# Bias rows by DMA, and a new order of work at the first queries and between two attentions

### What is the reference?

```python
# layer 0, for each batch element: x is 112x512, ctx is 375x512, 16 heads of 128
for a in (1, 2):                                  # two cross-attentions, one after the other
    h = layer_norm(x)
    q, k, v = h @ wq + bq, ctx @ wk + bk, ctx @ wv + bv     # 512 -> 16 * 128
    k, v = concat(k, bias_k), concat(v, bias_v)             # one more key and value per head
    x = x + softmax(q @ k.T / sqrt(128)) @ v @ wo + bo
x = x + gelu(layer_norm(x) @ w_fc1 + b_fc1) @ w_fc2 + b_fc2
# layer 1: 16 heads of 32 over [ctx, x]; its values are h @ kv_w + kv_b, and then an MLP
# layer 2: 32 heads of 16, 8 heads of keys and values; its values are ctx @ Wv + bv
# layer 3: one head over ctx
```

### What was edited?

- `wide`, its five GpSimd copies, the ten transposing matmuls (`bias_rows`, at the first N) and ScalarE's two copies into `brow` are left out. The SyncE queue instead gathers the biases out of `cols` in HBM into a DRAM tensor `bias_row`, with five transfers of 128 single elements, and then broadcasts that row to 126 partitions with one transfer; they are issued after loads 12 and 14.
- The splitting of pieces 2 and 3 of K0 moves from behind the third value tile to in front of it.
- At head 15 the output product of head 13 and the attention of head 14 stand before the key projection of head 16. A new step F does the first of the four chunks of value tile 1 of quad 4 before the last output product of the first attention; `V` then does the other three, and it now stands before the key projection of head 17.
- In heads 16 to 19 the value tiles of the next quad begin one head earlier.

```diff
@@ -91,23 +91,26 @@
         if h == H0 - 2:
             o.append(fill[0])
         if h == H0 - 1:
-            o.append(("K", n + 1) if more else fill[1])
-
-        ahead = j if quad == 0 else j - 1
+            o += [("W", n - 2), ("A", n - 1), ("K", n + 1)] if more else [fill[1]]
+
+        ahead = j if h < QH else j - 1
         if 0 <= ahead < KT and (quad + 1) % (H0 // QH):
             o.append(("V", quad + 1, ahead))
         if h < H0 - 2:
             o.append(("K", n + 2))
-        if h:
+        between = h == H0 - 1 and more
+        if h and not between:
             o.append(("A", n - 1))
         if h < H0 - 2:
             o.append(("Q", n + 2))
-        if h >= 2:
+        if h >= 2 and not between:
             o.append(("W", n - 2))
         if h == H0 - 1:
             o += [("T", n), ("W", n - 1), ("A", n)]
             if more:
-                o += [("W", n), ("LN", 1), ("K", n + 2), fill[1], ("N", 1), fill[2], ("Q", n + 1), ("Q", n + 2)]
+
+                o += [("F",) + fill[1][1:], ("W", n), ("LN", 1), fill[1], ("K", n + 2), ("N", 1), fill[2],
+                      ("Q", n + 1), ("Q", n + 2)]
             else:
                 o += [fill[2], ("W", n)]
     return o
@@ -122,7 +125,7 @@
     values = [f"V{g}" for g in range(NQUAD)] + ["l1v", "l2kv"]
 
     o = [("X",) + u for u in (pieces[0], pieces[1], ("V0", 0), ("V0", 1))]
-    after = {("K", 0): [("V0", 2), ("V0", 3)], ("V", 0, 2): pieces[2:QH],
+    after = {("K", 0): [("V0", 2), ("V0", 3)], ("N", 0): pieces[2:QH],
              ("Q", 0): [("V1", 0), ("V1", 1)], ("Q", 1): [("V1", 2), ("V1", 3)], ("R", 0): pieces[QH:LEAD + 2]}
     at = 0
     for w in work:
@@ -297,8 +300,8 @@
             qraw = l0("qraw", [P, QRING, PIECE])
             bias_k = Split(l0, "bias_k", [P, NHEAD])
 
-            wide = l0("wide", [P, C + 1, KW])
-
+
+        bias_row = nc.dram_tensor("bias_row", (1, D + P), F32, kind="Internal").ap()
         late = keep
         k1 = Split(late, "k1", [P, C, KEYS1])
 
@@ -343,7 +346,7 @@
         setup, qcols_made, ident_zero, ident_made = sem("setup"), sem("qcols_made"), sem("ident_zero"), sem("ident_made")
         bias_k_high, bias_k_split = sem("bias_k_high"), sem("bias_k_split")
         mask_made, late_pads = sem("mask_made"), sem("late_pads")
-        wide_made, brow_done, brow_out = sem("wide_made"), sem("brow_done"), sem("brow_out")
+        bias_row_loaded, brow_loaded = sem("bias_row_loaded"), sem("brow_loaded")
 
         proj_done, proj_high, proj_out = sem("proj_done"), sem("proj_high"), sem("proj_out")
         key0, v_row = sem("key0"), sem("v_row")
@@ -534,7 +537,20 @@
                 sp.dma_start(vrow[:, :], d["vrows"][0:1, :]).then_inc(vrow_loaded, 16)
                 load_query(2)
 
-                after = {PACED[0] + 2: lambda: load_row(0), PACED[0] + 5: lambda: load_row(1), PACED[0] + 6: lambda: load_row(2),
+                def load_bias_row():
+
+                    for name, n, lo in (("l1_v", C, 0), ("l2_v", 1, D)):
+                        at = COLS[name][0]
+                        for i in range(n):
+                            to = bias_row[0:1, lo + i * P:lo + (i + 1) * P]
+                            sp.dma_start(to, d["cols"][:, at + i:at + i + 1].rearrange("p o -> o p"),
+                                         allow_slow_non_contiguous=True).then_inc(bias_row_loaded, 16)
+
+                def load_bias_rows():
+                    sp.wait_ge(bias_row_loaded, 16 * (C + 1))
+                    sp.dma_start(brow[:, :], bias_row[0:1, :].broadcast_to((KW, D + P))).then_inc(brow_loaded, 16)
+
+                after = {PACED.stop: load_bias_row, PACED.stop + 2: load_bias_rows, PACED[0] + 2: lambda: load_row(0), PACED[0] + 5: lambda: load_row(1), PACED[0] + 6: lambda: load_row(2),
                          AT["l1o"]: lambda: [load_row(3), load_row(4)], AT["m1up3"]: lambda: load_row(5),
                          AT["l2o"]: lambda: [load_row(6), load_row(7)]}
                 for i in range(PACED[0], len(LOADS)):
@@ -589,20 +605,25 @@
                     for i in range(n):
                         pe.matmul(to[:, 0:P], ident[:, :], ident[:, :], start=True, stop=True)
 
-                def tile_values(u, name, t):
-                    bank_turn(pe, u)
-                    for k in range(C):
+                def tile_values(u, name, t, chunks):
+                    if chunks[0] == 0:
+                        bank_turn(pe, u)
+                    for k in chunks:
                         if t == 0:
                             split_ready(pe, name, k)
                         mm = products(pe, unit_bank(u)[0:KW, :], key_tile(k, t), vpart(name, k * D, D), k == 0,
                                       k == C - 1)
-                    mm.then_inc(proj_done, 1)
+                    return mm
 
                 def V(quad, t):
-                    tile_values(("V", quad, t), f"V{quad}", t)
+                    begun = ("F", quad, t) in ORDER
+                    tile_values(("V", quad, t), f"V{quad}", t, range(1 if begun else 0, C)).then_inc(proj_done, 1)
+
+                def F(quad, t):
+                    tile_values(("V", quad, t), f"V{quad}", t, range(1))
 
                 def L1V(t):
-                    tile_values(("L1V", t), "l1v", t)
+                    tile_values(("L1V", t), "l1v", t, range(C)).then_inc(proj_done, 1)
 
                 def K(n):
                     quad, j = divmod(n, QH)
@@ -617,15 +638,7 @@
                                       c.at(slice(None), k, slice(0, SKB)), k == 0, k == C - 1)
                     mm.then_inc(proj_done, 1)
 
-                def bias_rows():
-                    pe.wait_ge(wide_made, C + 1)
-                    for i in range(C + 1):
-                        to = xbank[0:KW, i * P:(i + 1) * P] if i < C else obank[0:KW, 0:P]
-                        pe.matmul(to, wide[:, i, :], ident[:, :], start=True, stop=True).then_inc(brow_done, 1)
-
                 def N(a):
-                    if a == 0:
-                        bias_rows()
                     pe.wait_ge(ln_normed, a + 1)
                     turn(a, xn)
 
@@ -664,8 +677,6 @@
                         pe.wait_ge(v_row, quad + 1)
                     if n:
                         pe.wait_ge(o_out, n)
-                    else:
-                        pe.wait_ge(brow_out, 2)
                     for t in range(KT):
                         mm = pe.matmul(obank[:, j * SQ:(j + 1) * SQ], v[:, quad % 2, t, j * P:(j + 1) * P],
                                        pt[:, n % 2, t, :], start=(t == 0), stop=(t == KT - 1))
@@ -680,7 +691,7 @@
 
                 pe.wait_ge(ident_made, 1)
                 busy(9, xbank)
-                do = {"V": V, "K": K, "N": N, "Q": Q, "S": S, "T": T, "A": A, "W": W, "L1V": L1V}
+                do = {"V": V, "F": F, "K": K, "N": N, "Q": Q, "S": S, "T": T, "A": A, "W": W, "L1V": L1V}
                 for step in ORDER:
                     if step[0] in do:
                         do[step[0]](*step[1:])
@@ -1005,10 +1016,6 @@
                                          bias=qcols[:, n:n + 1]).then_inc(proj_high, 1)
                     if n + QRING < NHEAD:
                         act.dma_start(qraw[:, n % QRING, :], d["qw"][n + QRING]).then_inc(q_loaded[n % QRING], 16)
-                    if n == 1:
-                        act.wait_ge(brow_done, C + 1)
-                        nc.scalar.copy(brow[:, 0:D], xbank[0:KW, :]).then_inc(brow_out, 1)
-                        nc.scalar.copy(brow[:, D:D + P], obank[0:KW, 0:P]).then_inc(brow_out, 1)
 
                 def S(n):
                     act.wait_ge(max_done, n + 1)
@@ -1293,7 +1300,7 @@
                                                    o.high[:, n % 3, :], ALU.add, ALU.subtract).then_inc(o_out, 1)
 
                 def L1V(t):
-                    dve.wait_ge(brow_out, 2)
+                    dve.wait_ge(brow_loaded, 16)
                     unit_done(dve, ("L1V", t))
                     nc.vector.tensor_tensor(v1[:, t, :], unit_bank(("L1V", t))[0:KW, :], brow[:, 0:D], ALU.add
                                             ).then_inc(proj_out, 1)
@@ -1575,9 +1582,6 @@
                     nc.gpsimd.tensor_scalar(qcols[:, at:at + 1], col(kept), 0.25, None, ALU.mult).then_inc(qcols_made, 1)
                     nc.gpsimd.tensor_scalar(qcols[:, at + 1:at + 2], col("l2_k"), col(kept), 0.25, ALU.mult, ALU.mult
                                             ).then_inc(qcols_made, 1)
-                for i in range(C + 1):
-                    bias = col("l1_v", i) if i < C else col("l2_v")
-                    nc.gpsimd.tensor_copy(wide[:, i, :], bias.broadcast_to((P, KW))).then_inc(wide_made, 1)
 
 
                 def V(quad, t):
```

### What does the profiler show before the change?

How to read it: one execution, slowest core, us unless ns; L and a number is a source line. 1 busy time by engine, 2 the same in 40 slices (tenths; PEclk the granted TensorE clock), 3 DMA queues, 4 the chain that set the end, 5 groups by cost and what they waited for, 6 DMA issues and landing times.

```text
span 418.9 us, 9008 instructions; the slowest of 8 cores (416.6 to 418.9 us)
## 1 busy us (share of the span) xinstructions
PE 404.5 (97%) x3371; PEld 352.1 (84%) x3371; DVE 255.7 (61%) x566; ACT 232.8 (56%) x564; POOL 84.0 (20%) x142
## 2 busy tenths in 40 slices
PE   7999999999998999999999999999999999899897
PEld 7878999999997888989999989987767987666786
DVE  3667675666678565756666744583693672787521
ACT  4465574555567355553735753574595653798310
POOL 1702351331333032523223322001001201000000
PEclk9999999999999999999999999999999999899999
DMA  7999897454443334343333433589611399800000
GB/s 175 236 286 274 221 328 249 159 207 133 142 155 120 116 142 152 132 145 128 107 129 142 174 104 109 184 264 310 242 78 45 131 311 263 301 2 2 2 2 23
DMA packets 15547, 67.32 MB, mean 161 GB/s; under 512 B 1752, under 2 KB 2840, under 8 KB 9232
## 3 DMA queue, kind: packets, MB, share of 16 engines
q1 hardware_dynamic: 11058, 58.77, 43.7%
q10 hardware_dynamic: 4446, 7.97, 6.4%
HBM read 66.50 MB, written 0.23 MB: 159 GB/s over the span
## 4 chain that ended last, share of the span: by engine, by line
PE 88%; ACT 4%; DVE 4%; issue 1%; DMA 1%; POOL 0%; SPq 0%; ACTq 0%; DVEq 0%
PE bank_proj L251 12%; PE bank_proj L253 12%; PE bank_proj L252 12%; PE bank_proj L638 6%; PE bank_o L670 5%; PE bank_o L260 4%; PE bank_x L251 4%; PE bank_s L260 4%; PE bank_x L253 3%; PE bank_x L252 3%; PE bank_s L790 2%; PE bank_o L810 2%; PE bank_t L655 2%; PE bank_proj L773 2%; PE bank_t L790 2%; PE bank_x L819 2%
## 5 line engine op out<-in xcount | busy, mean ns | idle before, releaser
L1212 DVE TENSOR_TENSOR piece_low<-raw,piece_high 128x512 fp32r<-128x512 f32 x100 | 71.2, 735 | 12.4 <-ACT piece_high L948 12.3
L1605 POOL TENSOR_SCALAR p<-p,rinv 112x376 f32<-112x376 f32 x32 | 39.2, 1226 | 161.7 <-DVE rinv L1312 161.7
L948 ACT CAST piece_high<-raw 128x512 fp32r<-128x512 f32 x100 | 59.7, 620 | 6.9 <-DMA raw<-in_block 4.9
L251 PE MATMUL bank_proj<-ctxT_high,piece_high 128*128 128x376 f32 (+1 forms) x144 | 49.2, 342 | 0.7 <-DVE piece_low L1212 0.7
L252 PE MATMUL bank_proj<-ctxT_low,piece_high 128*128 128x376 f32 (+1 forms) x144 | 48.6, 338 | 0.0
L253 PE MATMUL bank_proj<-ctxT_high,piece_low 128*128 128x376 f32 (+1 forms) x144 | 48.6, 337 | 0.0
L251 PE MATMUL bank_proj<-vblock_high,ctxT_high 128*126 128x512 f32 (+1 forms) x120 | 46.4, 386 | 0.3 <-DVE vblock_low L1212 0.2
L253 PE MATMUL bank_proj<-vblock_high,ctxT_low 128*126 128x512 f32 (+1 forms) x120 | 45.9, 383 | 0.0
L252 PE MATMUL bank_proj<-vblock_low,ctxT_high 128*126 128x512 f32 (+1 forms) x120 | 45.8, 381 | 0.0
L986 ACT ACTIVATE kT_high<-bank_proj,cols 128x375 fp32r<-128x375 f32 x32 | 18.3, 573 | 40.2 <-PE bank_proj L253 40.2
L1212 DVE TENSOR_TENSOR vblock_low<-raw,vblock_high 128x512 fp32r<-128x512 f32 x38 | 31.2, 826 | 12.5 <-ACT vblock_high L948 12.5
(11 more groups left out here) (232 smaller groups left out, 857.1 us busy)
## 6 DMA issues: line engine op xcount, KB each, us to landing
raw<-in_block SPq DMA_DIRECT2D x32, 1024.0 KB, 6.5
qraw<-in_qw ACTq DMA_DIRECT2D x29, 256.0 KB, 3.2
raw<-in_m0up SPq DMA_DIRECT2D x4, 1024.0 KB, 5.7
raw<-in_m1up SPq DMA_DIRECT2D x4, 1024.0 KB, 8.1
raw<-in_block SPq DMA_DIRECT2D x8, 256.0 KB, 5.2
row<-in_rows SPq DMA_DIRECT2D x8, 224.0 KB, 11.0
raw<-in_l1q SPq DMA_DIRECT2D x1, 1024.0 KB, 10.4
raw<-in_l1kl SPq DMA_DIRECT2D x1, 1024.0 KB, 6.9
```

The costliest lines, as they stand in the source:

```text
L251: pe.matmul(out, sh, mh, start=first, stop=False)
L948: nc.scalar.copy(split_piece(u)[0], raw_piece(u)).then_inc(w_high, 1)
L1212: nc.vector.tensor_tensor(low, raw_piece(u), high, ALU.subtract).then_inc(w_split, 1)
L1605: nc.gpsimd.tensor_scalar(p[:, n % 2, 0:SKB], p[:, n % 2, 0:SKB], rinv[:, n % 2:n % 2 + 1], None, ALU.mult).then_inc(p_normed, 1)
```

### How long did it take before?

| | us |
|---|---|
| times measured | 421.08, 422.13, 467.72 (median 422.13) |
| profiled execution: its own time | 420.72 |
| profiled execution: span of the slowest core (2) | 418.9 |
| spans of the other cores | 416.6 to 417.6 |
| TensorE busy, matmuls | 404.5 (97%) |
| VectorE busy | 255.7 (61%) |
| ScalarE busy | 232.8 (56%) |
| GpSimd busy | 84.0 (20%) |

### What was predicted before the run?

TensorE, busy 97% of the span, was taken to bound the kernel. Gains of 1.1 + 0.4 + 0.9 + 0.4 = 2.8 us, less 0.3 given back, took about 421.4 to 418.9 us, range 417.0 to 421.0.

### Did it help?

Run time went up by 0.6%.

| | before | after |
|---|---|---|
| median of all runs, us | 421.89 | 424.44 |
| ratio, 95% interval | | 1.006 (1.0033 to 1.0088): 2.5 us slower |
| profiled execution: its own time | 420.72 | 423.20 |
| profiled execution: spans of the cores | 416.6 to 418.9 | 418.8 to 421.4 |
| profiled execution: matmuls of TensorE | 404.5 | 403.7 |

The account below looks back on a forecast made before the run.

Parts of the forecast that it names:

- a start of 421.4: Time assumed for the kernel before, as the middle measured time (422.13) lies above the profiled run (420.72).
- the ten transposing matmuls go, 1.1 us: Bias rows, 19.50 to 20.59 us: TensorE's ten matmuls go, with no wait before or after; about 1.1 us.
- most of the 0.5 us before the first scores goes: First scores: the 0.5 us wait for the first query's low part mostly goes, two low pieces moving earlier; counted 0.4.
- 0.3 had been given back: Discount of 0.3 us: DMA over 90% busy up to about 45 us, so pieces may come too late.
- 0.9 us are won between the attentions: Between the attentions: of 1.2 us waited in two places for a low head output, 0.9 us are won.
- the 0.4 us at head 16 go: Head 16: the 0.4 us wait for normalised weights goes, as a value tile now runs behind its scores.
- the bias row by DMA "should hide": Bias row made by DMA, issued behind load 12, wanted only at layer 1's value tiles, so it should hide.
- The way to a slower time that was named: Gather of 640 single elements could hold the load queue, stalling TensorE 5 us: 424 us; slower by over 2%: 0.02.
- The sum of gains, 2.8 us: Four places of TensorE's work together: 1.1 + 0.4 + 0.9 + 0.4 = 2.8 us, before 0.3 is given back.

### Why was the prediction wrong?

The prediction was 418.9 us, 2.5 us less than a start of 421.4. Measured was a median of 424.44 us against 421.89, 2.5 us more, and clear of the uncertainty (ratio 1.006, 1.0033 to 1.0088).

The main cause is the gather of the bias row. It reads 640 single numbers of four bytes from HBM, and around it the 16 DMA engines of the slowest core move 37 GB/s instead of 264 (66 to 74 us; 15 to 73 instead of 180 to 279 over all cores). The load of the query weights of head 10 takes 24.9 us to land, and TensorE stands still for it, by 4.9 us in the slowest core and by 1.9 to 4.3 in the others. TensorE has 20 us of other work between the issue of such a load and its use, and waits for what is beyond that. With five transfers of as many bytes out of contiguous places (other numbers than the biases), and with the copy within HBM, the broadcast and SyncE's wait as they were, the kernel took 418.61 us, 5.6 us less by the ratios, and no core waited for query weights. With the old bias rows and the new order it took 419.49 us, and with the gather in the old order it was 2.6 us slower than before (ratio 1.0061).

Step by step:

- That the ten transposing matmuls go, 1.1 us: right. They took 1.09 us with no wait around them, and the layer norm's transposes now follow the value tile directly.
- That most of the 0.5 us before the first scores goes: right for that wait, too high as a gain. From the layer norm's transposes to the first scores it was 5.64 us and is 5.10, in all cores. But TensorE then waits for a value block that isn't split yet, 0.36 us in the slowest core and 0.78 in the mean, where the kernel before waits 0 to 0.5; 0.3 had been given back because pieces may come too late. In six cores the load of that block is indeed late; in the slowest it isn't.
- That 0.9 us are won between the attentions: right. From the scores of head 15 to the second layer norm's transposes it was 12.90 us (126.93 to 139.83), and is 11.95 us (132.00 to 143.95); the two waits of 1.2 us fell to one of 0.2.
- That the 0.4 us at head 16 go: right. TensorE has no wait from 142 to 160 us.
- That the bias row by DMA "should hide", as it is wanted only 190 us later: wrong. This is the step that failed. It asked when the result of the gather is needed, and not what the gather does to transfers that share its engines. The row did come in time; the weights behind it didn't. The way to a slower time that was named (elements gathered one by one hold up loads, 5 us, 424 us) is near to what happened: the 1 MB loads of the queue that issued the gather did land late (20.5 us in the median instead of 6.3), but the load that TensorE waited for was one of ScalarE's queue. That its time fits so well is in part luck, as the lower clock behind the wait was not in it. It should have been in the sum or in the range, whose upper end was 421.0.
- What the prediction did not have at all is the clock. In the slowest core, after the stand of 4.9 us, the granted clock averages 0.78 for 7.3 us, some of it at 1.2 GHz, which costs another 1.6 us. Six of the eight cores show such a dip behind their wait.

The sum of gains, 2.8 us (2.5 after the discount), agrees with the kernel whose transfers were contiguous: 3.1 us (1.9 to 4.2). In the slowest core the losses are 4.9 + 1.6 = 6.5 us against gains of about 2.9 (1.09 + 0.54 + 0.95 + 0.36), so 3.6 us; that core's span grew from 417.6 to 421.4 us.

With the gather in the old order the cores wait 1.1 us in the mean for query weights, and 3.3 with the new order. TensorE reaches the wait at the same time in both (85.1 us in the mean of the cores that wait, and 85.0), but in the old order the load lands sooner after its issue (at most 23.3 us, against 21.9 to 24.9). Why is open; both figures are of one execution each.

The Trainium skill, "DMA: Bandwidth & Descriptors", section "Rules for kernel authors", says that a strided last dimension "Lowers to one descriptor per element" and is to be rearranged; the trace agrees, as the contiguous form had 560 packets fewer, which is what 640 of 4 bytes against 80 of 32 would give. The same page, section "Issuing engines are not separate DMA queues", says that transfers of all issuing engines run on the same 16 DMA engines and interleave. By that, ScalarE's loads suffer from SyncE's gather, and the trace agrees: the query loads, issued by ScalarE, took 19.0 us in the median from 55 to 90 us, and 5.8 without the single elements.

Why single elements are so dear stays open. Source and size of the packets changed together, and a gather straight into SBUF wasn't tried, so reading scattered numbers, writing four bytes at a time to HBM, or both may be what the engines wait for.

### What carries over to other kernels?

Before a small transfer is called hidden, count its elements, not its bytes, and look at which loads will be in flight with it, on any queue, and how much slack their readers have: 2.5 KB in 640 elements cost 5.6 us here, as loads with 20 us of slack took up to 24.9. Lay such a row out contiguously in HBM beforehand, or put the gather where fewer loads are in flight; moving it later by ten loads won back most of that (ratio 0.9967 against 0.9927 with contiguous transfers), but left the engines slow and one load within 0.2 us of its use. When a stall of TensorE is priced, think of what a lower clock behind it may cost: here it was 1.6 us behind 4.9 in the slowest core, and nothing in two of the eight.

### What was not expected of the hardware?

- Five transfers of 128 elements of four bytes took 11.2 to 27.5 us to land with the engines crowded (DMA share over 0.9 ahead of them). In a stretch with a share of about 0.4 they took 7.4 to 18.5 us, in the three cores that show it.
- Loads of 1 MB beside them landed in 20.5 us instead of 6.3, and loads of 256 KB in 19.0 instead of 5.8 (medians of the slowest core, 55 to 90 us). From 66 to 74 us the engines moved 15 to 73 GB/s, with a busy share between 0.37 in the slowest core and 0.94 in another, so the share tells little about how much they move.
- The contiguous form, five transfers of 512 bytes from HBM to HBM, had no such effect, though each still took 8.9 to 11.9 us to land.
